# A decoder layer on one core: the context folded into the query and output weights, the engines' lists reordered, one layer norm's statistics derived from another's

### What is the reference?

```python
def _L0_xattn_ref(q, kv, Wq, Wk, Wv, Wo, bo):          # q: 2x2048x512, kv: 2x77x256
    ...
    qh = (q @ Wq).reshape(B, N, NUM_HEADS, HEAD_DIM).transpose(0, 2, 1, 3)   # 16 heads of 64
    kh = (kv @ Wk).reshape(B, M, NUM_HEADS, HEAD_DIM).transpose(0, 2, 1, 3)
    vh = (kv @ Wv).reshape(B, M, NUM_HEADS, HEAD_DIM).transpose(0, 2, 1, 3)
    attn = jax.nn.softmax(jnp.einsum('bhnd,bhmd->bhnm', qh, kh) * scale, axis=-1)
    out = jnp.einsum('bhnm,bhmd->bhnd', attn, vh)
    ...
    return out @ Wo + bo
...
    h = bitlinear(layernorm(x, ln1_g, ln1_b), w1, b1)   # bitlinear: absmax int8 rows, ternary weights
    h = bitlinear(layernorm(gelu(h), ln2_g, ln2_b), w2, b2)
...
    x = _layernorm(x + _L0_xattn_ref(x, ctx_512, ...))
    x = _layernorm(x + _L0_ffn_ref(x, ...))
```

### Which lines change?

Keys are multiplied into Wq and values into Wo, once per sequence in the setup: M = Wq_h K_h^T (512 x 1232, 16 heads of 77 columns) and VW = V_h Wo_h (1232 rows padded to 1280, the bias bo in a spare row that meets a column of ones). A chunk then needs one split product x M for its scores, ten f32 transposes of probabilities, and one split product P VW. The projection by Wq, the f32 scores, the f32 product with V and their evictions are gone; the probabilities are split into f16 halves instead. The first feed-forward layer norm takes its statistics from the layer norm ahead of it: with variance v, its factor is (v(1+eps)+eps^2)^-0.5, so one pass of statistics and one small power go. The two casts and norms of 512 columns move from VectorE to ScalarE, and `x1b` is gone. w1 and w2 are staged in the same buffer, one after the other. The turns are unrolled without a loop, and each engine's list is a new order in which stages are up to nine turns apart.

```diff
-LAST = 6
+LAST = 9
...
-        wqhi = sb("wqhi", [P, KD, DI], F16)
...
+        mhi = sb("mhi", [P, KD, B, CW], F16)
+        mlo = sb("mlo", [P, KD, B, CW], F16)
+        vhi = sb("vhi", [P, B, NT, DM], F16)
+        vlo = sb("vlo", [P, B, NT, DM], F16)
...
             for i in range(2):
-                sp.dma_start(staged_w2[i].rearrange("p (k n) -> p k n", n=DM), w2_src[:, i * KF // 2:(i + 1) * KF // 2, :]).then_inc(S[f"w2_in{i}"], 16)
+                sp.wait_ge(S["wdone"], i + 1)
+                sp.dma_start(staged[i].rearrange("p (k n) -> p k n", n=DM), w2_src[:, i * KF // 2:(i + 1) * KF // 2, :]).then_inc(S[f"w2_in{i}"], 16)
...
+            for k in range(KD):
+                for g, (j0, nj) in enumerate(GROUPS):
...
+                    for j in range(nj):
+                        for s in range(2):
+                            mm = pe.matmul(dst[s][:, j * B * M_CTX:(j + 1) * B * M_CTX], wqT[s * HD:(s + 1) * HD, j0 + j, k * P:(k + 1) * P],
+                                           KT[s * HD:(s + 1) * HD, j0 + j].rearrange("p b m -> p (b m)"), start=True, stop=True)
+                    mm.then_inc(S["unit_full"], 2)
...
             for b in range(B):
+                for t in range(NT):
+                    dst = opened(M_FIRST + M_UNITS + b * NT + t)
+                    mine = pairs_of(t)
+                    for j in mine:
+                        at = STRIP[j] + t * P - j * 2 * M_CTX
+                        mm = pe.matmul(dst[:, :], VS[:, b, at:at + P], wo[:, j, :], start=(j == mine[0]), stop=(j == mine[-1] and t < NT - 1))
...
+            pe.wait_ge(S["fused_lo"], M_UNITS + V_UNITS)
             pe.wait_ge(S["wdone"], 4)
...
+            for m in range(NCH + LAST):
...
+                    split_matmul(pe, bank[7][:, :], lambda t: pthi[:, t, :], lambda t: ptlo[:, t, :],
+                                 lambda t: vhi[:, seq(c), t, :], lambda t: vlo[:, seq(c), t, :], NT).then_inc(S["wo_full"], 1)
...
+                    for h0, nh in HEADS_OF:
+                        cols = slice(h0 * M_CTX, (h0 + nh) * M_CTX)
+                        mm = split_matmul(pe, bank[h0 // 6][:, 0:nh * M_CTX], lambda k: xhi[:, k, :], lambda k: xlo[:, k, :],
+                                          lambda k: mhi[:, k, seq(c), cols], lambda k: mlo[:, k, seq(c), cols], KD)
+                    mm.then_inc(S["sc_full"], 1)
...
+            for v in range(M_UNITS):
+                fused_hi(v)
+            magnitudes(0, w1_cols, "w1_in")
+            for v in range(M_UNITS, M_UNITS + NT + 4):
+                fused_hi(v)
+            ternary(0, w1_cols)
+            for v in range(M_UNITS + NT + 4, M_UNITS + V_UNITS):
+                fused_hi(v)
+            magnitudes(1, w2_cols, "w2_in")
+            ternary(1, w2_cols)
...
+                    dve.tensor_scalar(vr["c"][:, 0:1], mv["c"][:, 1:2], EPS, None, ALU.add)
+                    dve.tensor_scalar(vr["c"][:, 1:2], mv["c"][:, 1:2], 1 + EPS, EPS * EPS, ALU.mult, ALU.add).then_inc(S["c_chain"], 1)
```

More of the change, by code:

```diff
@@ L1006 @@
 KF = DF // P
-PW = 2 * M_CTX
-PER_BANK = 3
+CW = H * M_CTX
+NT = -(-CW // P)
+PRW = NT * P
+ONE = CW
+GROUPS = ((0, 3), (3, 3), (6, 2))
 SCALE = HD ** -0.5
+CSCALE = 64.0
+PSCALE = 256.0
 MAGIC = 1.5 * 2.0 ** 23
@@ L1012, with strip_starts @@
 CLIP = 1e-5
-LAST = 6
+LAST = 9
+SLOTS = 8
+HEADS_OF = ((0, 6), (6, 6), (12, 4))
+PROBS = ((0, 4, 0), (4, 4, 1), (8, 2, 0))
+def strip_starts():
+    starts = [0]
+    for j in range(1, PAIRS):
+        edge = j * 2 * M_CTX
+        left = edge % P
+        starts.append(starts[-1] + 2 * M_CTX + max(left, P - left))
+    return starts
+STRIP = strip_starts()
+STRIPS = STRIP[-1] + 2 * M_CTX + P
 def attention_ffn(nc, x1_d, ctxT_d, wq_d, wk_d, wv_d, wo_d, bo_d, g1_d, n1_d, w1T_d, b1_d, g2_d, n2_d, w2T_d, b2_d, out_d, B, NB):
@@ L1038, in attention_ffn @@
-        V = sb("V", [P, B, DI])
-        big = sb("big", [P, 16800])
+        big = sb("big", [P, 16384])
         half_w = KD * DF // 2
[L1041 to L1045, removed]
@@ new lines, in attention_ffn @@
+        wo = big[:, 4096:8192].rearrange("p (j n) -> p j n", j=PAIRS)
+        staged = [big[:, 2 * half_w + i * half_w:2 * half_w + (i + 1) * half_w] for i in range(2)]
+        x = big[:, 0:4096].rearrange("p (c n) -> p c n", c=SLOTS)
+        h1 = big[:, 4096:8192].rearrange("p (c n) -> p c n", c=2)
+        pr = big[:, 8192:10752].rearrange("p (c n) -> p c n", c=2)
+        hx = big[:, 10752:11264]
+        ob = big[:, 11264:11776]
+        pthi = big[:, 11776:12416].bitcast(F16).rearrange("p (k t) -> p k t", k=NT)
@@ L1057, in attention_ffn @@
         wv = wkv[:, 2048:4096].rearrange("p (k n) -> p k n", k=KC)
[L1058 to L1067, removed]
+        g1, n1, b2 = (sb(n, [P, DM]) for n in ("g1", "n1", "b2"))
+        rows = sb("rows", [P, 3, DF])
+        b1, g2, n2 = (rows[:, n, :] for n in range(3))
+        ctxT = g1[:, 0:KC * B * M_CTX].rearrange("p (b k m) -> p b k m", k=KC, b=B)
+        KT = b1[:, 0:PAIRS * B * M_CTX].rearrange("p (j b m) -> p j b m", j=PAIRS, b=B)
+        bo_row = b1[0:1, 1280:1280 + DM]
+        one_hot = b1[0:1, 1800:1800 + P]
+        VS = rows[:, 1:3, 0:STRIPS]
         ident = sb("ident", [P, P])
@@ L1095, in split_matmul, with pairs_of, fused_of, kv_puts @@
             return mm
[L1097 to L1118, removed]
+        def pairs_of(t):
+            return [j for j in range(PAIRS) if j * 2 * M_CTX < (t + 1) * P and (j + 1) * 2 * M_CTX > t * P]
+        def fused_of(unit, dst):
+            k, rest = divmod(unit, len(GROUPS) * 2)
+            g, s = divmod(rest, 2)
+            j0, nj = GROUPS[g]
+            return dst[:, k, :, :].rearrange("p b (j s m) -> p j s b m", j=PAIRS, s=2)[:, j0:j0 + nj, s]
+        def kv_puts(unit):
+            return unit + 1 if unit < len(GROUPS) else len(GROUPS) + sum(V_PUTS[:unit - len(GROUPS) + 1])
         block = ctx.enter_context(nc.Block())
@@ L1137, in _ @@
+            for dst, src in ((b1, b1_d), (g2, g2_d), (n2, n2_d)):
                 sp.dma_start(dst[:, :], src.partition_broadcast(P)).then_inc(S["rows_in"], 16)
[L1138 to L1158, removed]
@@ L1160, in _, with load @@
-            turns(sp, turn)
-            for s in range(2):
-                sp.wait_ge(S[f"stored{s}"], 16 * NCH // 2)
+            def load(ch):
+                if ch >= 2:
+                    sp.wait_ge(S["xT"], ch - 1)
+                if ch >= SLOTS:
+                    sp.wait_ge(S["f_chain"], (ch - SLOTS) * 5 + 1)
+                sp.dma_start(x[:, ch % SLOTS, :], x1_d[ch * P:(ch + 1) * P, :]).then_inc(S[f"x_in{ch % 2}"], 16)
+            load(0)
+            for m in range(NCH + LAST):
+                if m + 1 < NCH:
+                    load(m + 1)
+                c = m - 7
+                if live(c):
+                    sp.wait_ge(S["f_chain"], c * 5 + 5)
+                    sp.dma_start(out_d[c * P:(c + 1) * P, :], ob).then_inc(S["stored"], 16)
@@ L1213, in _ @@
-            turns(pool, turn)
+            pool.wait_ge(S["hot_zero"], 1)
+            pool.memset(one_hot[:, ONE % P:ONE % P + 1], 1.0).then_inc(S["hot_set"], 1)
+            pool.wait_ge(S["wdone"], 4)
+            pool.memset(pr[:, :, ONE + 1:PRW], 0.0).then_inc(S["pt_one"], 1)
+            pool.memset(pr[:, :, ONE:ONE + 1], 1.0).then_inc(S["pt_one"], 1)
+            for m in range(NCH + LAST):
+                c = m - 7
+                if live(c):
+                    pool.wait_ge(S["g2_mul"], c + 1)
+                    pool.tensor_tensor(h1[:, c % 2, :], h1[:, c % 2, :], n2[:, :], ALU.add).then_inc(S["n2_add"], 1)
+                c = m - 9
+                if live(c):
+                    pool.wait_ge(S["f_chain"], c * 5 + 4)
+                    if c >= 1:
+                        pool.wait_ge(S["f_chain"], (c - 1) * 5 + 5)
+                    pool.tensor_tensor(rs["f"][:, :], vr["f"][:, :], half[:, 0:1], ALU.pow).then_inc(S["pw_f"], 1)
+                c = m - 4
+                if live(c):
+                    pool.wait_ge(S["c_chain"], c * 5 + 3)
+                    if c >= 1:
+                        pool.wait_ge(S["hx_chain"], (c - 1) * 6 + 1)
+                    if c >= 1:
+                        pool.wait_ge(S["x2_set"], c)
+                    if c >= 1:
+                        pool.wait_ge(S["c_chain"], (c - 1) * 5 + 5)
+                    pool.tensor_tensor(rs["c"][:, :], vr["c"][:, :], half[:, :], ALU.pow).then_inc(S["pw_c"], 1)
+                c = m - 8
+                if live(c):
+                    pool.wait_ge(S["x2_set"], c + 1)
+                    if c == 0:
+                        pool.wait_ge(S["rows_in"], 6 * 16)
+                    row = x[:, c % SLOTS, :]
+                    pool.tensor_tensor(row, row, b2[:, :], ALU.add).then_inc(S["x2b_set"], 1)
+                c = m - 6
+                if live(c):
+                    pool.wait_ge(S["e_chain"], c * 3 + 2)
+                    if c >= 1:
+                        pool.wait_ge(S["h_norm"], c)
```

(212 more changed lines are left out.)

775 lines of the change are left out of this document (410 added, 365 removed).

### What does the profiler show before the change?

How to read it: one execution, slowest core, us unless ns; L and a number is a source line. 1 busy time by engine, 2 the same in 40 slices (tenths; PEclk the granted TensorE clock), 3 DMA queues, 4 the chain that set the end, 5 groups by cost and what they waited for, 6 DMA issues and landing times. The chain is left out here.

```text
span 2839.7 us, 59139 instructions
## 1 busy us (share of the span) xinstructions
PE 2633.7 (93%) x18775; PEld 1742.1 (61%) x18836; DVE 2213.0 (78%) x4641; ACT 1725.4 (61%) x2330; POOL 927.2 (33%) x1153
## 2 busy tenths in 40 slices
PE   3999999999999999999999999938999999999974
PEld 1665666566566566566566566527667667666642
DVE  7886887887887787788688688644888878878875
ACT  6664665565566466466466466452777767767753
POOL 1221211221222222122122122102566656656654
PEclk7999999999999999999999999959999999999997
DMA  7000100100100100100100010070000000000000
GB/s 247 23 30 27 50 22 27 50 22 30 53 23 30 46 23 22 61 23 22 54 23 29 27 35 22 34 281 15 13 24 24 16 24 24 16 24 24 16 12 15
DMA packets 47540, 112.45 MB, mean 40 GB/s; under 512 B 5344, under 2 KB 5984, under 8 KB 46432
## 3 DMA queue, kind: packets, MB, share of 16 engines
q1 hardware_dynamic: 47328, 109.65, 11.3%
HBM read 92.60 MB, written 17.04 MB: 39 GB/s over the span
## 5 line engine op out<-in xcount | busy, mean ns | idle before, releaser
L722 DVE SCALAR_TENSOR_TENSOR m_xbc<-m_raw,m_cw,m_xbc 128x512 f32<-128x512 f32 x960 | 704.6, 748 | 125.3 <-ACT m_xbc L565 71.6
L152 PE MATMUL m_pj<-m_xhi,m_whi 128*128 128x512 f16 x1280 | 488.2, 381 | 16.4 <-DVE m_wlo L701 15.4
L152 PE MATMUL m_pj<-m_xlo,m_whi 128*128 128x512 f16 x1280 | 487.7, 381 | 0.0
L152 PE MATMUL m_pj<-m_xhi,m_wlo 128*128 128x512 f16 x1280 | 487.6, 381 | 0.0
L564 ACT ACTIVATE m_raw<-m_pj 128x512 f32<-128x512 f32 x320 | 191.3, 598 | 272.2 <-PE m_pj L152 271.7
L281 POOL COPY m_tails<-m_raw 128x3 f32 (+1 forms) x320 | 125.1, 391 | 634.2 <-ACT m_xbc L565 628.5
L571 ACT ACTIVATE m_xbc<-m_xbc 128x512 f32<-128x512 f32 x320 | 202.1, 632 | 177.4 <-DVE m_xbc L722 176.8
L565 ACT ACTIVATE m_xbc<-m_pj,m_cb,m_cw 128x512 f32<-128x512 f32 x320 | 247.9, 775 | 0.0
L152 PEld LDWEIGHTS m_pj<-m_xhi,m_whi 128*128 (+1 forms) x1280 | 132.1, 103 | 142.7 <-DVE m_wlo L701 15.8
L152 PEld LDWEIGHTS m_pj<-m_xhi,m_wlo 128*128 (+1 forms) x1280 | 125.8, 98 | 153.0 <-issue 3.3
L152 PEld LDWEIGHTS m_pj<-m_xlo,m_whi 128*128 (+1 forms) x1280 | 125.9, 98 | 125.8 <-issue 2.8
(11 more groups left out here) (266 smaller groups left out, 6320.5 us busy)
## 6 DMA issues: line engine op xcount, KB each, us to landing
m_cumB<-cums SPq DMA_DIRECT2D x64, 512.0 KB, 3.7
m_xin<-in_x SPq DMA_DIRECT2D x8, 1024.0 KB, 6.2
m_decG<-in_x SPq DMA_DIRECT2D x8, 1024.0 KB, 5.4
a_big<-x SPq DMA_DIRECT2D x32, 256.0 KB, 2.7
out<-a_ob SPq DMA_DIRECT2D x32, 256.0 KB, 2.0
m_ybuf<-in_winT SPq DMA_DIRECT2D x6, 1024.0 KB, 5.5
m_xbc<-in_winT SPq DMA_DIRECT2D x6, 1024.0 KB, 5.8
a_big<-in_w1T SPq DMA_DIRECT2D x2, 2048.0 KB, 20.1
```

The costliest lines, as they stand in the source:

```text
L152: mm = eng.matmul(out, a(k), b(k), start=(k == 0 and a is (xhi_ if swap else whi_) and b is (whi_ if swap else xhi_)), stop=(k == n - 1 an ...
L722: dve.scalar_tensor_tensor(out=acc, in0=raw[slot][:, k:k + T], scalar=cw[:, bass.ds(ch, 1), k], in1=acc, op0=ALU.mult, op1=ALU.add).then_i ...
```

### What were the times without the change?

| what | value |
|---|---|
| time, median of 3 runs | 2837.64 us (2835.95 to 2839.03) |
| span of the profiled execution | 2839.7 us |
| setup of `attention_ffn`, from its first weight DMA to the issue of the first chunk's load | 1851.5 to 1911.1 us |
| first chunk's transposes start | 1913.87 us |
| one turn: from the transposes of one chunk (L1294) at 2376.30 to those of the next at 2402.15 us | 25.85 us |
| whole span, busy share: TensorE, VectorE, ScalarE, GpSimd | 93%, 78%, 61%, 33% |
| 1900 to 2000 us and 2700 to 2800 us: TensorE busy | 74.29 and 68.20 us of 100 |

### What was expected?

TensorE was taken to set the pace, with VectorE nearly as full after the change. The terms were 2838 - 72 (turns) + 47 (setup) + 5 (filling and draining) = 2818 us, 2815 likeliest, range 2778 to 2850 us.

### Did it help?

Faster: a run takes 3.5% less time than it did.

The changed kernel took 2738.82 us (2736.51 to 2740.07, four runs) against 2838.34 us before: the ratio is 0.9647, with a 95% interval of 0.9634 to 0.9661. The profiled execution after has a span of 2738.1 us, so the two profiles differ by 101.6 us.

What follows compares the result with a forecast made beforehand.

Steps and rivals of the forecast that it cites:

- Step 1: Steady turns: 25.85 us less 2.6 us of TensorE columns, plus 0.4 us of waits, gives 23.6 us.
- Step 2: Loop over turns: no term for its jumps back; the shorter turn was taken over 32 chunks, saving about 72 us.
- Step 3: Setup: w2's load waits for w1's ternary form, its work begins no sooner than 1937, turns start some 47 us later.
- Step 4: Filling and draining of the pipeline: one more turn of depth costs about 5 us more.

### Why was the prediction wrong?

The direction was right and so was the mechanism that it named, fewer columns for TensorE; the size was off by 76 us. The kernel went from 2838.3 to 2738.8 us. The forecast was a sum: 72 us less from shorter turns, 47 more for the setup, 5 more for filling and draining. The profiles show 104 less in the turns up to the last chunk (filling included), 30 more in the setup, and 28 less in the draining. So all three terms failed, each to the same side.

**The main cause: TensorE streams less per chunk, and nothing else stops it.** With 15 matmuls of 462 columns per chunk put into the changed kernel, so that TensorE had about its old load, the time went back to 2827.2 us: 88.4 of the 99.5 us gained. Each full turn grew from 22.33 to 25.25 us, just the 15 x 0.195 us that the matmuls stream. TensorE was busy in every microsecond of the full turns, in the changed kernel as in the one with these 15 matmuls. This step of the prediction, columns times 0.216 us per 512, held: 13.8 us of attention per turn were measured, 14.1 forecast, and 16.7 before. The Trainium skill, "TensorE: Matmul & The Clock Gate", section "Back-to-back issue gap", gives N / 2.4 + 2.5 ns for an isolated warm matmul, 216 ns at 512 columns; the trace agrees with 6.47 us for thirty, though these are a stream. The 131 ns that the Trainium skill gives in the same section for a sustained stream is not what this trace shows.

**Step 1, a turn of 23.6 us: too long by 1.3 us.** The prediction took the old turn of 25.85 us, subtracted the 2.6 us of columns, and added 0.4 us of waits for a denser VectorE list. Thereby it carried the old order's waits along (TensorE had been idle for 3.8 of 200 us, 0.5 us a turn) and put new ones on top. The new order has none, with VectorE busy 87% of the turn. The 1.3 us are these 0.5 and 0.4 us and 0.3 us of attention (13.8 instead of 14.1 us), with 0.1 us left over. That VectorE was not about to bind is shown by a run: with the layer norm's statistics computed again beside the derived ones, VectorE was busy 91% and the time was 2737.0 us, unchanged. The statistics that the algebra saves earned nothing by themselves.

**The order is what makes the columns count.** With one addition of 4.5 us on GpSimd put back behind the multiplication ahead of it, and no work added, the changed kernel took 2857.4 us, 0.7% more than before the change: TensorE waited 2.9 us in a turn for the probabilities, and most turns took 27.1 us. Part of that is the clock: the turns in which it fell behind the wait took 26.4 to 27.1 us, the others 25.4 us. So the gains of fewer columns and of the new order don't simply add up: with that one operation out of place, the kernel with the fewer columns had no gain left to show. What the fewer columns earn under the whole old order was not run. The Trainium skill, "PSUM — Partial Sum Buffer", section "Engine vs sequencer instructions", says that ScalarE, VectorE and GpSimd work strictly in the order of their lists and that matmuls start in program order; the trace of that run agrees, the scaling starts only when the addition ahead of it has ended, at 2381.01 us.

**Step 2, the loop: not seen.** In the kernel before, VectorE stood 3.69 us at the loop's jump back, waiting for nothing that the profile shows, and the two jumps made the full turns 10.8 us longer in sum. The prediction multiplied the plain turn by 32 and left that out. With the loop unrolled, and loads issued across the old jump, the kernel before took 2830.2 us, 8.1 us less. Which of the two did it was not tried.

**Step 3, the setup: 47 us forecast, 30.1 measured.** The chain was named rightly (w2 is loaded only when w1's ternary form is made), but what stands ahead of w2 took less time than was allowed for it: w2's magnitudes began at 1919.5 us instead of 1937. The prediction gave no price for the single products, so which one was too high can't be said. At the rate of the old score products (2.26 us for eight) the 64 products for M, of 64 partitions each, would take 18 us; the trace has TensorE on them for 12.2 us, waits for their evictions included (1872.3 to 1884.5 us).

**Step 4, filling and draining: 5 us more forecast, less measured.** The filling fell by 12.4 us and the draining by 27.6 us (144.3 to 116.7 us). The prediction counted one more turn of depth as 5 us more. What the filling gained came with the columns: with them given back it took 180.5 us, 8 us more than before. The draining belongs to the lists and not to the columns: with the columns given back it stayed at about 118 us. Nor was it the loop: with that unrolled, the kernel before drained in 142.9 us. What in the lists did it was not settled. The theory tried, that GpSimd's multiplication and addition were the loop that paced it, failed: with five of these additions left out of the draining turns the kernel before lost only 8.1 us, because a chain through both feed-forward products, one of them at a granted clock of 0.55, was nearly as long. That the new lists, in which these products belong to different turns, cut that chain is argued from the traces and not shown by a run.

### What carries over to other kernels?

Price a reordered pipeline from the busy sum of its fullest engine, with no waits carried over from the old order, and look for the closed chain of dependences that could be longer than that sum: here one misplaced 4.5 us operation on GpSimd, which was busy two thirds of the turn, cost 119 us. Work saved on an engine that is not the fullest can be worth nothing; put it back as dead work and look. Price filling, full turns, draining and jumps of a loop each from its own rows, not by a count of turns.

### What did the runs show of the hardware?

- A jump back of a loop over eight unrolled turns left VectorE idle for 3.69 us with no releaser in the profile, and TensorE for 3.58 us behind it; behind that, from 2294.2 to 2300.1 us, the granted clock was 0.50. The turns around the two jumps were 4.9 + 1.1 and 3.7 + 1.2 us longer.
- With a pause of TensorE of 2.2 to 3.0 us in each turn the granted clock of the stretch was 0.95 instead of 1.00. In most turns matmuls ran at half rate for a while behind the pause, so at 1.2 instead of 2.4 GHz (1.71 instead of 0.86 us for four of 512 columns); such turns took 26.4 to 27.1 us, and those without a lowered clock 25.4 us.
- Transposes in f32 of 128 x 128 followed each other by 0.11 us (0.44 us for four) at the full clock.
